# A compressed-interaction tower on one core: moving VectorE's layer-1 work, TensorE's layer-1 blocks and the G products to other steps of a group

## What was changed

Product 0 of layer 1 is made two groups ahead, ahead of step 33, and one extra product 0 (for group 1) is made before the loop. Products 1 to 6 move from steps 4, 8, ... 24 to 3, 6, 13, 16, 23, 26; TensorE's blocks from 7, 11, ... 31 to 2, 8, 11, 18, 21, 28, 31. The low half of x moves from step 35 to 36, the sum of z1 from 37 to 38. In each chunk the matmul into G moves from step 7 to 6 and its copy from 9 to 8. After the loop the same matmul keeps its place (step 7 of the last ten).

```diff
-PRODUCT_AT = [4 * j for j in range(BLOCKS)]
-BLOCK_AT = [7 + 4 * j for j in range(BLOCKS)]
-X_HIGH, X_LOW, SUM_Z1 = 34, 35, 37
+AHEAD_AT = 33
+PRODUCT_AT = [None, 3, 6, 13, 16, 23, 26]
+BLOCK_AT = [2, 8, 11, 18, 21, 28, 31]
+X_HIGH, X_LOW, SUM_Z1 = 34, 36, 38
 PREP, PREP_COPY = 20, 22
 
-SUM_X2, MAKE_G, COPY_G = 0, 7, 9
+SUM_X2, MAKE_G, COPY_G = 0, 6, 8
...
-            def group(T, g, nxt):
+            def group(T, g, nxt, nxt2):
...
                 if nxt:
-                    for j, at in enumerate(PRODUCT_AT):
-                        others.append((at, lambda j=j: product(T, g + 1, j)))
+                    for j in range(1, BLOCKS):
+                        others.append((PRODUCT_AT[j], lambda j=j: product(T, g + 1, j)))
                     others.append((X_LOW, lambda: x_low(T, g + 1)))
                     others.append((SUM_Z1, lambda: sum_z1(T, g + 1)))
+                if nxt2:
+                    others.append((AHEAD_AT, lambda: product(T, g + 2, 0)))
                 in_steps(bank_work, others)
 
             def tile(T):
                 for g in range(GROUPS):
-                    group(T, g, not (is_tile(T, TILES - 1) and g == GROUPS - 1))
+                    last = is_tile(T, TILES - 1)
+                    group(T, g, not (last and g == GROUPS - 1), not last or g < GROUPS - 2)
 
             for j in range(BLOCKS):
                 product(0, 0, j)
             x_low(0, 0)
             sum_z1(0, 0)
+            product(0, 1, 0)
             all_tiles(dve, tile)
...
-                if i == MAKE_G:
+                if i == MAKE_G + 1:
                     make_G(K - 1, TILES - 1, TILE_CHUNKS - 2)
```

## The computation

```python
def _L0_rec_ref(x0, k0, k1, k2):              # x0: (1024, 40, 16), gathered from 40 tables
    x = x0
    outputs = []
    for k in (k0, k1, k2):                    # (128,40,40), (128,128,40), (128,128,40)
        x = jnp.einsum('bhd,bmd,ohm->bod', x, x0, k)
        outputs.append(jnp.sum(x, axis=-1))
    return jnp.concatenate(outputs, axis=1)
...
    z = _L0_rec_ref(e, L0_rec_k0, L0_rec_k1, L0_rec_k2)
    h = jnp.concatenate([z, dense_ctx], axis=1)
    h = jnp.maximum(h @ W_top1 + b_top1, 0.0)       # 400 -> 512
    h = jnp.maximum(h @ W_top2 + b_top2, 0.0)       # 512 -> 256
    y = h @ W_top3
```

## Where the time went without the edit

| | before |
|---|---|
| median of 3 runs | 1392.04 us (1391.23 to 1396.07) |
| profiled execution: its own time, span | 1394.51 us, 1392.7 us |
| TensorE busy | 1333.9 us (96%) |
| its weight loads | 988.4 us (71%) |
| VectorE busy | 1062.2 us (76%) |
| ScalarE busy | 811.8 us (58%) |
| GpSimd busy | 1017.8 us (73%) |
| one fold on VectorE | 4 instructions a bank, 342 ns each |
| one product on VectorE | 901 ns in the mean |
| TensorE's share of the chain that ended last | 87% |

### Its profile

The page is one execution under the profiler, slowest core; times in us unless marked ns, Lnnn a source line. Parts: engine busy times, 40 slices in busy tenths (PEclk is TensorE's granted clock), DMA queues, the critical chain, the costliest instruction groups (busy, mean ns, idle before and its releaser), DMA issues.

```text
span 1392.7 us, 26056 instructions
## 1 busy us (share of the span) xinstructions
PE 1333.9 (96%) x5620; PEld 988.4 (71%) x5620; DVE 1062.2 (76%) x2978; ACT 811.8 (58%) x2805; POOL 1017.8 (73%) x870
## 2 busy tenths in 40 slices
PE   1889999999999999999999999999999999999998
PEld 1566777777677776777677776777777777777677
DVE  2578888888788888888787888887788887666563
ACT  1456666666566666666666666666666665555462
POOL 7788888787788778787787787878778786643341
PEclk9999999999999999999999999999999999999998
DMA  6531222222222222222222222222222222120000
GB/s 168 190 98 46 64 65 68 69 51 63 61 47 56 65 67 59 55 65 58 45 61 67 67 53 59 60 49 54 66 67 60 53 65 49 45 59 8 3 2 1
DMA packets 132158, 83.72 MB, mean 60 GB/s; under 512 B 93871, under 2 KB 99247, under 8 KB 131776
## 3 DMA queue, kind: packets, MB, share of 16 engines
q1 hardware_dynamic: 121792, 79.89, 21.2%
q0 software_dynamic: 10240, 2.64, 2.4%
HBM read 75.91 MB, written 3.94 MB: 57 GB/s over the span
## 4 chain that ended last, share of the span: by engine, by line
PE 87%; POOL 4%; DVE 3%; issue 3%; DMA 1%; ACT 1%; DVEq 0%; SPq 0%; POOLq 0%; ACTq 0%
PE Y L696 20%; PE Y L697 19%; PE Y L698 19%; PE pX L604 13%; PE pG L616 5%; PE pP L628 4%; POOL rows L311 3%; DVE acc L426 2%; DVE prod L390 1%; PE pP L674 1%; PE pG L628 1%; PE pG L592 1%; POOL acc L344 1%; PE pP L669 1%; PE pP L668 1%
## 5 line engine op out<-in xcount | busy, mean ns | idle before, releaser
L538 ACT ACTIVATE scaled<-Y,eT 128x128 f32<-128x128 f32 x2560 | 728.8, 370 | 522.1 <-PE Y L698 494.2
L426 DVE SCALAR_TENSOR_TENSOR acc<-Y,eT,acc 128x128 f32<-128x128 f32 x2560 | 715.2, 342 | 258.0 <-PE Y L698 238.2
L696 PE MATMUL Y<-k1H,xH 128*128 128x512 f32 x1280 | 637.5, 498 | 21.3 <-DVE acc L426 14.5
L344 POOL TENSOR_TENSOR acc<-acc,scaled 128x512 f32<-128x512 f32 x384 | 502.5, 1308 | 96.4 <-ACT scaled L538 81.0
L697 PE MATMUL Y<-k1L,xH 128*128 128x512 f32 x1280 | 507.3, 396 | 0.0
L698 PE MATMUL Y<-k1H,xL 128*128 128x512 f32 x1280 | 507.0, 396 | 0.0
L311 POOL DMA_INDIRECT rows<-in_table,idx x300 | 314.6, 1049 | 48.6 <-issue 18.9
L696 PEld LDWEIGHTS Y<-k1H,xH 128*128 128x128 f32 x1280 | 242.2, 189 | 127.0 <-issue 54.0
L340 POOL TENSOR_TENSOR acc<-scaled 128x512 f32<-128x512 f32 x128 | 166.7, 1302 | 192.4 <-ACT scaled L538 191.9
L697 PEld LDWEIGHTS Y<-k1L,xH 128*128 128x128 f32 x1280 | 243.4, 190 | 90.0 <-issue 52.8
L698 PEld LDWEIGHTS Y<-k1H,xL 128*128 128x128 f32 x1280 | 241.1, 188 | 57.3
(11 more groups left out here) (69 smaller groups left out, 294.7 us busy)
## 6 DMA issues: line engine op xcount, KB each, us to landing
prod<-e SPq DMA_DIRECT2D x224, 240.0 KB
eRep<-e SPq DMA_DIRECT2D x32, 240.0 KB
rows<-in_table,idx POOLq DMA_INDIRECT x300
eBlk<-eT SPq DMA_DIRECT2D x256, 10.0 KB
e<-rows SPq DMA_DIRECT2D x192, 20.0 KB
G<-in_k SPq DMA_DIRECT2D x1, 2560.0 KB, 11.2
mixed<-e SPq DMA_DIRECT2D x32, 80.0 KB
k<-in_k SPq DMA_DIRECT2D x1, 2560.0 KB
```

The source lines that it names most:

```text
L344: pool.tensor_tensor(total, total, scaled[:, i, :], ALU.add).then_inc(add_done, 1)
L426: dve.scalar_tensor_tensor(total, Y[s % RING][:, q * H:(q + 1) * H], eT[:, g % 2, c, m:m + 1], total, ALU.mult, ALU.add).then_inc(stt_done, 1)
L538: o = act.activation(scaled[:, a, q * H:(q + 1) * H], Y[s % RING][:, q * H:(q + 1) * H], ACT.Copy, scale=eT[:, g % 2, c, m:m + 1])
L696: pe.matmul(y_, xH[:, half, x], k1H[:, w], start=True, stop=False)
```

## On the chip

Run time went down by 0.99%.

The changed kernel took 1378.14 us in the median (1375.76 to 1380.52) against 1393.64 us (1391.23 to 1396.07) for the kernel before, the three runs of the table and one more: a ratio of 0.9901, 95% interval 0.9882 to 0.992. TensorE is busy 1327.7 us (97%), VectorE 1106.5 us (80%).

The account below looks back on a forecast made before the run. The prediction took TensorE, busy 96% of the span, to bound the middle of the kernel. It summed 1392 - 10 (waits removed) + 1 (start) = 1383 us, range 1374 to 1393 us.

Parts of the forecast that it names:

- Steps 0 and 20 stack a sum, a product and a fold on VectorE; two thirds of its 12.2 us of waits go.: TensorE's weight loads waiting for VectorE's folds, per 1000 us: stacked items move three steps apart, removing two thirds of 12.2 us.
- A quarter of ScalarE's 8.3 us goes.: TensorE's weight loads waiting for ScalarE's copies out of the ring, 8.3 us per 1000 us: a quarter goes.
- The copy of G comes a step earlier, so the 6.5 us ahead of the prep go.: Weight loads waiting for the copy of G ahead of the prep: all 6.5 us per 1000 us goes.
- Half of a wait is real loss: 8 us per 1000.: Weight loads run ahead of their products, so about 16.7 us of waits removed gives 8 per 1000, some 10 in all.
- The start costs 1 us.: First group: the early product's loads make step 33 stall a microsecond or two, taking back 1 us.
- The other side, a late low half of x: Between step 33 and the next group: low half 0.3 us late in 31 groups, gains cancelled, 1401 us; slower 0.11.

## Looking back

### Why the prediction was right, and where not

The forecast was 1383 us, faster, from a TensorE that stops waiting; the kernel took 1378.14 us, 0.9901 of before. The main cause stands: **TensorE was the bound, and the change fills or removes nearly all its waits.** Between 300 and 1140 us it was idle 10.3 us before and 0.6 us after. The steady part, 21 group intervals, gave 16.9 us; 11.5 of them came from the five over a turn of the loop over tiles, which shrank from 204.7 to 193.2 us together; the whole profiled executions are 18.0 us apart.

TensorE fills five PSUM banks in turn, one a step, and two of its waits for them mattered. The costlier was that for the bank of step 6, which TensorE may refill only when VectorE has folded step 1; it comes in every group and is longest at a turn. Moving the matmul into G one step earlier, alone, filled most of it and gave 11.7 us in the same 21 intervals; the kernel took 1378.9 us, as little as with the whole change. The other is the wait for ScalarE's bank of step 0, at a turn only, 5.2 us in all: it goes when TensorE's blocks stand at their new steps and comes back, 4.6 us, with the blocks alone at their old ones.

No part of the gain is VectorE's work as such: VectorE became busier (1106.5 us against 1062.2) while the kernel became faster.

Term by term:

- *"Steps 0 and 20 stack a sum, a product and a fold on VectorE; two thirds of its 12.2 us of waits go."* Right about step 0, not about step 20. With product 0 alone made two groups ahead, the kernel took 1381.79 us, 0.9926 of before; with products 1 to 6, the low half of x and the sum of z1 put back to their old steps in the changed kernel it took 1379.42 us, no clear difference from 1378.14. The waits measured at the weight loads fell by a third (12.2 to 8.4 us), not two.
- *"A quarter of ScalarE's 8.3 us goes."* Mis-sized: 5.9 us went. The forecast read the waits as spread over the groups. TensorE's matmuls waited for ScalarE five times between 300 and 1140 us, 5.2 us in all, once at each turn of the loop; there ScalarE and VectorE stand still for 2.4 us at once, and TensorE then waited 0.96 us and again 0.86 us. After the change a block (1.02 us) and the matmul into G (0.72 us) lie in those waits, and TensorE lost 0.19 us.
- *"The copy of G comes a step earlier, so the 6.5 us ahead of the prep go."* Wrong in mechanism. The idle stretch ahead of the prep is still there, 6.9 us in 1000. Yet G's move alone gave 13 us (1378.9 us, 0.9901): its matmul fills TensorE's wait for the bank of step 6. And in the changed kernel it is what holds the rest together: with G put back alone the kernel took 1402.75 us, slower than before the change, because the layer-1 block that used to stand between ScalarE's bank and the prep, and so to cover the copy of G, had been moved ahead of that bank, and TensorE then waited 0.64 us at the prep of each group (0.86 us after a turn).
- *"Half of a wait is real loss: 8 us per 1000."* The step that failed most, in size. The steady part gained 16.9 us in 843 us, 20 per 1000. TensorE's idle time gave 9.7 us of it. At two of the five tile ends the granted clock fell from 1.00 to 0.50 (2.4 to 1.2 GHz) for some 3 us after the two waits, and those intervals took 1.6 us more than the other three (41.9 against 40.3 us): 3.2 us. The other 4 us are, by an estimate, short waits that no row shows as idle, because the matmul ahead is drawn as still running: the one for the bank of step 6 cost 0.36 - 0.14 = 0.22 us (the spacing of two matmul starts in one group against the usual one), in 16 groups 3.5 us. The Trainium skill, "TensorE: Matmul & The Clock Gate", section "A second HAM failure mode: psum-queue depth-cycling", tells of small idle gaps between groups of matmuls, as it cycles through PSUM banks, that cost a re-throttle and re-warm beyond the gaps themselves; the trace before agrees in part: two pairs of gaps, 1.82 and 1.95 us together, were each followed by some 3 us at half clock, three pairs as long were not, and no such stretch is in the steady part of the changed kernel.
- *"The start costs 1 us."* Mis-sized: 7.55 us. The forecast checked the early product of the third group, which did wait 1.54 us for its load, and not the moved block. The changed kernel was 7.55 us behind after the first group; the groups up to 265 us won that back. TensorE's block 0 in the very first group, now at step 2, waited 6.8 us for a product whose rows were still being loaded, with one bank filled ahead of it; ScalarE, GpSimd and the gathers behind them all slid. This step charged the start to the wrong item. With that single block at step 7 the changed kernel took 1371.8 us, 0.986 of before.
- *The other side, a late low half of x*, did not come: in the steady part TensorE waited for it nowhere.

So the direction was foreseen for the right reason, and the closeness of the number was partly luck: a steady gain taken too small by 12 us per 1000, and a gain in the groups up to 265 us that was not counted apart, met a loss at the start taken too small by 6.5 us. (The forecast also took a group as about 42 us; the steady ones took 39.8 to 41.9 us. Nothing in the sum hangs on it.)

Gains did not add. G's move gave 13 us and the early product 10 us, each alone, both because the fold of step 1 stops holding up the bank of step 6; either one brings a group away from a turn from 39.85 to 39.6 us, where TensorE has nothing left to wait for. With both, and products 1 to 6 spread, but TensorE's blocks at their old steps, the kernel took 1375.16 us, which the runs do not separate from the changed kernel. By the marks the blocks' new steps give 0.5 to 0.8 us in each of three groups of tile 0 and 0.8 to 1.2 us at four of the five tile ends, and cost 8.5 us at the start.

Left open: why ScalarE and VectorE stand still at a tile's end. It comes where the program's loop over tiles turns; between tiles 0 and 1, where the loop does not turn, neither engine stands still like that, and TensorE shows no such gap at a turn. What the traces add: the DMA queue that the profile calls "instruction" (q14) moved 6 or 7 packets in the 10 us around each turn (4 and 3 where these fell in two such stretches) and 0 to 2 in every other 10 us between 240 and 1130 us, in the kernel before and in the changed one. The loading of instructions is therefore a candidate, argued and not shown; no run took the loop away. How much of the gain at tile ends is the clock's was read from two intervals, not isolated.

### What to carry to other kernels

Where one engine is the bound and is over 95% busy, find its few long waits by position, not by total: look at the period of each repeated stage and take the longest. Putting the bound engine's own unrelated work into the wait can do as much as hurrying the engine it waits for (13 and 10 us here). A table of steps is one system: each moved item may have been covering another's latency, so undo every part alone from the final state (here that cost 24.6 us), and check the first pass through the table apart, where buffers are still being filled.

### What the hardware showed

- At each of five turns of the loop TensorE had two idle stretches within 3 us, 1.8 to 1.95 us together (0.96 and 0.86 us at the first), and was busy otherwise. After two of the five the granted clock was 0.50 for some 3 us, after three it stayed at 1.00. With G's move alone the pairs were 1.3 to 1.4 us together (0.93 and 0.36 us at the first), and it stayed at 1.00 five times out of five. The length of the gaps alone does not tell the two cases apart.
- ScalarE stood still 2.35 to 2.85 us and VectorE 2.07 to 2.67 us at each turn of the loop, in all eight kernels. VectorE's is put down to "issue" each time, ScalarE's to "issue" or to a bank of TensorE's, once to GpSimd.
- VectorE's product of 120x512 took 901 ns in the mean before and 1100 ns after, with the same operands; in 224 products that is 201.6 and 246.5 us, which is all that VectorE became busier by. The median is 0.69 us in both, the longest 2.15 and 2.38 us. Between 300 and 1140 us every product of over 0.8 us, 40 before and 67 after, overlaps one of GpSimd's additions (1.29 us each) by 0.5 us or more; so do some of those that took 0.69 us. So a product is not a fixed cost, and the schedule alone moved its mean; that GpSimd's additions are the reason was read from the overlap, not isolated. It is off the path here (VectorE had 20% of the span free). One such pair in the changed kernel:

```profile
455.68 2.02 DVE L393 TENSOR_TENSOR prod<-prod,eRep 120x512 f32<-120x512 f32 x1
455.85 1.29 POOL L347 TENSOR_TENSOR acc<-acc,scaled 128x512 f32<-128x512 f32 x1
```
